# Two-layer vision transformer on 8 cores: the first attention looped by thirds of the queries instead of by heads

**Profile.** The page is one execution under the profiler, slowest core; times in us unless marked ns, Lnnn a source line. Parts: engine busy times, 40 slices in busy tenths (PEclk is TensorE's granted clock), DMA queues, the critical chain, the costliest instruction groups (busy, mean ns, idle before and its releaser), DMA issues.

```text
span 1175.1 us, 17219 instructions; the slowest of 8 cores (1165.1 to 1175.1 us)
## 1 busy us (share of the span) xinstructions
PE 947.6 (81%) x5532; PEld 740.9 (63%) x5532; DVE 938.1 (80%) x3602; ACT 672.4 (57%) x987; POOL 139.4 (12%) x259
## 2 busy tenths in 40 slices
PE   2689999999999989989889977556654348889996
PEld 2578999999889877666667755323433324555554
DVE  1389999889787968889789988789999578877751
ACT  1288888888788868767667764132222031444443
POOL 0000000000000001032222213023533040000000
PEclk9899999999999999989889999676876568888887
DMA  4222012220222112022020200100000000000000
GB/s 109 67 54 55 15 41 55 54 49 7 55 54 55 24 32 54 10 47 55 1 54 1 55 1 4 21 4 2 0 1 1 1 0 1 1 1 1 1 7 12
DMA packets 27127, 31.21 MB, mean 27 GB/s; under 512 B 15555, under 2 KB 20766, under 8 KB 27038
## 3 DMA queue, kind: packets, MB, share of 16 engines
q1 hardware_dynamic: 25734, 29.01, 11.4%
q10 hardware_dynamic: 1304, 1.11, 0.3%
HBM read 4.36 MB, written 0.52 MB: 4 GB/s over the span
## 4 chain that ended last, share of the span: by engine, by line
PE 44%; DVE 40%; ACT 5%; issue 5%; POOL 2%; SPq 2%; DMA 1%; DVEq 0%; ACTq 0%
PE ps L1438 35%; PE ps L1644 6%; DVE stage L1165 4%; DVE rings L1079 4%; DVE top L1146 3%; DVE best L1163 3%; DVE rings L1076 3%; DVE sims L1143 2%; DVE stage L1366 2%; DVE sims L1122 2%; DVE pt_rest L1093 2%; POOL stage L619 2%; ACT pt_high L692 1%; DVE top L1118 1%; ACT rings L692 1%
## 5 line engine op out<-in xcount | busy, mean ns | idle before, releaser
L1079 DVE CUSTOM_DVE_ANT_0 rings<-rings 114x1025 f32<-114x1025 f32 x144 | 177.4, 1232 | 5.0
L692 ACT ACTIVATE rings<-ps 114x1026 f32<-114x1026 f32 (+1 forms) x146 | 150.1, 1028 | 45.2 <-PE ps L1477 23.6
L790 ACT ACTIVATE rings<-rings,rowmax 114x1025 f32<-114x1025 f32 x144 | 165.1, 1146 | 10.8 <-DVE rowmax L1079 10.7
L1644 PE MATMUL ps<-ident,rings 114*114 114x114 f32 x1296 | 151.8, 263 | 10.6 <-DVE pt_rest L1093 5.5
L1644 PEld LDWEIGHTS ps<-ident,rings 114*114 114x114 f32 x1296 | 135.8, 135 | 33.7 <-issue 25.6
L1438 PE MATMUL ps<-pt_whole,v_whole 114*128 114x342 f32 x432 | 140.7, 463 | 0.0
L887 ACT ACTIVATE big<-ps 114x684 f32<-114x684 f32 (+1 forms) x108 | 75.5, 739 | 102.4 <-PE ps L1438 101.4
L1366 DVE TENSOR_REDUCE stage<-ps 114x1 f32<-114x342 f32 (+1 forms) x216 | 99.1, 507 | 35.6 <-PE ps L1438 35.5
L1076 DVE TENSOR_SCALAR rings<-rings 114x1025 f32<-114x1025 f32 x144 | 101.9, 707 | 30.9 <-ACT rings L692 29.9
L619 POOL TENSOR_TENSOR stage<-top 114x16 f32<-114x16 f32 (+5 forms) x144 | 41.0, 322 | 651.4 <-DVE top L1126 569.4
L1438 PE MATMUL ps<-k_both,q_high 128*114 128x342 f32 x432 | 112.3, 369 | 5.8 <-DMA q_rest<-kq_rest 5.8
(11 more groups left out here) (260 smaller groups left out, 1735.2 us busy)
## 6 DMA issues: line engine op xcount, KB each, us to landing
q_high<-kq_high SPq DMA_DIRECT2D x32, 256.5 KB, 4.8
q_rest<-kq_rest SPq DMA_DIRECT2D x32, 256.5 KB, 4.9
k_both<-kq_high SPq DMA_DIRECT2D x16, 256.5 KB, 3.0
k_both<-kq_rest SPq DMA_DIRECT2D x16, 256.5 KB, 3.9
base<-in_position_table SPq DMA_DIRECT2D x1, 513.0 KB
w_vo<-in_L_attn_Wv ACTq DMA_DIRECT2D x1, 512.0 KB
w_o<-in_L_attn_Wo ACTq DMA_DIRECT2D x1, 512.0 KB
routes<-in_L_ffn_W_q SPq DMA_DIRECT2D x2, 256.0 KB
```

The costliest lines, as they stand in the source:

```text
L692: return nc.scalar.activation(dst, src, ACT.Copy)
L790: nc.scalar.activation(mring[:, u % 3, 0:SEQ], mring[:, u % 3, 0:SEQ], ACT.Exp, bias=rowmax[:, u % UNITS:u % UNITS + 1], scale=-1.0, accum ...
L1079: nc.vector.tensor_tensor_reduce(out=mring[:, s % 3, 0:SEQ], in0=ring[:, s % 3, 0:SEQ], in1=mring[:, s % 3, 0:SEQ], scale=-1.0 / math.sqrt ...
L1644: last = nc.tensor.transpose(ps[0:T, at:at + T], mring[:, u % 3, T * kt:T * (kt + 1)], ident[0:T, 0:T])
```

**Starting point.**

- time, median of 3 (lowest, highest): 1185.82 us (1173.67, 1236.61)
- the profiled execution: 1176.97 us
- its span, core 5 (the other cores 1165.1 to 1168.2): 1175.1 us
- PE busy: 947.6 us, 81%
- DVE busy: 938.1 us, 80%
- ACT busy: 672.4 us, 57%
- POOL busy: 139.4 us, 12%
- DMA packets, total bytes: 27127, 31.21 MB
- last long mask pass of the stream starts: 714.29 us
- second image's first norm after the stream starts: 731.11 us
- `pt_rest` subtraction, line 1093: 88.2 us of DVE, x72
- `kq` parts to their places, median from issue to landing: 3.0 to 4.9 us

**Task.**

```python
def attn0(x):                       # 8 heads, K = 64
    q, k, v = x @ Wq, x @ Wk, x @ Wv
    scores = einsum('bqhk,bshk->hbqs', q, k) / sqrt(64)
    scores = where(scores == 0, -1e9, scores)
    att = softmax(scores)
    o = einsum('hbqs,bshd->bqhd', att, v).reshape(b, s, H * D) @ Wo + bo
    return norm(o + x) * gamma + beta

def ffn0(x):                        # product-key lookup, 8 heads, 64 keys a side
    q = x @ W_q
    sim = einsum('pbnhd,hkpd->pbnhk', q, keys)
    sx, ix = top_k(sim[0], 16); sy, iy = top_k(sim[1], 16)
    scores, pk = top_k(sx[..., :, None] + sy[..., None, :], 16)
    hid = gelu(x @ down_embed[pk])
    return (softmax(scores) * hid) @ up_embed[pk]

h = concat(cls_tok, x @ W + position)
h = h + attn0(layernorm(h))
h = h + ffn0(layernorm(h))
h = h + attn1(layernorm(h))         # one head of 128, one query row zeroed, chosen from image 0
h = h + routed_attention(layernorm(h))   # 8 heads of 16, one of three weight sets
```

**Patch.** The stream's order becomes image, third of the queries, head, tile: 24 slots (a phase) finish a third of an image's tokens in all heads. Keys and values of all eight heads of an image stay in SBUF (`k_all`, `v_all`). The keys are projected by pairs of heads, one job a third of the tokens; the first image's key jobs run three in every six slots and the values' jobs one a slot in the first phase, and the second image's from slots 56 and 58 on. The queries are projected by pairs of heads for one third at a time. The parts pass through a staging buffer of three, and then by DMA to their places.

The first image's product with the values becomes one float32 product as the second image's was, and `pt_rest` and `v_rest` are gone. The ring of copied scores has two buffers instead of three.

The norm after the attention is cut in 31 steps for each third, placed up to three a slot, and each finished third's lookup begins 12 slots after its norm. Five of the six thirds are normed in the stream, and 12 of the 18 tiles are looked up in it (9 before); 6 tiles are left for the time beside the second attention (9 before), whose nine score tiles stay as they were.

```diff
 MASKED = -1.0e9
-TOKENS_SLOT = UNITS - NT
-LOOK_SLOT = UNITS + 20
-STATS_SLOT = 11
+PHASE = 3 * H0
+PAIRS = STREAM // 6
+STATS_SLOT = 1
 RSTD_SLOT = STATS_SLOT + NT
-NORM_SLOT = 50
-SETUP_SLOTS = (37, 38, 40, 41, 46, 47)
+NORM_SLOT = 22
+TOKENS_SLOT = 33
+SETUP_SLOTS = (25, 26, 28, 29, 31, 32)
+KEY_SLOTS = (2, 4, 5)
 HIDDEN_STEP = 3
-PAIR_SLOTS = (1, 2, 4)
-MOVES = 6
-WHOLE_HEADS = range(H0, IMAGES * H0)
...
+def block_of(cc):
+    return cc // CHUNKS, cc % CHUNKS // H0, cc % H0
+def post_slot(g):
+    return PHASE * (g + 1) + 7
+def look_slot(g):
+    return post_slot(g) + 12
+def tile_slot(lt):
+    return look_slot(lt // 3) + 6 * (lt % 3)
+def post_steps(slot, place):
+    found = []
+    for g in range(GROUPS - 1):
+        k = 3 * (slot - post_slot(g)) + place
+        found += [(g, k)] if 0 <= k < POST_STEPS else []
+    return found
+LOOK_AT = (1, 2, 2, 4, 5, 5, 7, 9, 9, 10, 12, 14)
 def look_steps(slot):
-    found = []
-    for t in range(NT):
-        a, b = sim_slot(2 * t), sim_slot(2 * t + 1)
-        after = sim_slot(2 * t + 3) + 4 if t + 1 < NT else b + 9
-        at = [a + 1, a + 1, a + 2, b + 1, b + 1, b + 2, b + 3, b + 3, b + 4, b + 4, b + 6, after]
-        found += [(t, step) for step, where in enumerate(at) if where == slot]
-    return found
+    return [(lt, step) for lt in range(LOOKS_IN) for step in range(len(LOOK_AT)) if tile_slot(lt) + LOOK_AT[step] == slot]
 def look_exps(slot):
-    return [t for t in range(NT) if slot == sim_slot(2 * t + 1) + 4]
+    return [lt for lt in range(LOOKS_IN) if slot == tile_slot(lt) + 7]
...
-    jobs = [(-1, 0, "p", 0, c) for c in range(NC)] + [(-1, 0, "m", 0, c) for c in range(4)]
+    jobs = [(-1, 0, "k", 0, c) for c in range(NC)] + [(-1, 0, "q", 0, 0)] + [(-1, 0, "m", 0, c) for c in range(4)]
     for s in range(STREAM + 10):
-        head, r = s // NT, s % NT
-        second = 1 if s < UNITS else 2
-        if s >= 9 and (s - 9) % 3 == 0 and (s - 9) // 3 < ALL_CHUNKS:
-            jobs.append((s, 0, "o", (s - 9) // 3 // NC, (s - 9) // 3))
-        if head + 1 < IMAGES * H0:
-            if r in PAIR_SLOTS:
-                jobs.append((s, 0, "p", head + 1, PAIR_SLOTS.index(r)))
-            if r in (6, 7, 8):
-                jobs.append((s, second, "v", head + 1, r - 6))
-        if s < NC:
-            jobs.append((s, second, "v", 0, s))
+        if s % 3 == 0 and 0 <= s // 3 - 3 < ALL_CHUNKS:
+            jobs.append((s, 0, "o", 0, s // 3 - 3))
+        if s % 6 == 1 and s // 6 + 1 < PAIRS:
+            jobs.append((s, 0, "q", s // 6 + 1, 0))
+        if s % 6 in KEY_SLOTS:
+            if s // 6 + 1 < 4:
+                jobs.append((s, 0, "k", s // 6 + 1, KEY_SLOTS.index(s % 6)))
+            if 0 <= s // 6 - 9 < 4:
+                jobs.append((s, 0, "k", 4 + s // 6 - 9, KEY_SLOTS.index(s % 6)))
+        if s < PHASE:
+            jobs.append((s, 1, "v", s // 3, s % 3))
+        if 0 <= s - 58 < PHASE:
+            jobs.append((s, 1, "v", H0 + (s - 58) // 3, (s - 58) % 3))
         if s in SETUP_SLOTS:
             jobs.append((s, 2, "w", 0, SETUP_SLOTS.index(s)))
-        if s == TOKENS_SLOT:
-            jobs += [(s, second, "t", 0, c) for c in range(NC)]
-        if 0 <= s - (LOOK_SLOT - 4) < NC:
-            jobs.append((s, second, "x", 0, s - (LOOK_SLOT - 4)))
-        if s == LOOK_SLOT - 1:
-            jobs.append((s, second, "d", 0, 0))
-        jobs += [(s, second, "s", 0, n) for n in range(2 * NT) if sim_slot(n) == s]
+        if 0 <= s - TOKENS_SLOT < NC:
+            jobs.append((s, 1, "t", 0, s - TOKENS_SLOT))
+        for g in range(GROUPS - 1):
+            if s == look_slot(g) - 1:
+                jobs.append((s, 1, "x", 0, g))
+            if s == look_slot(g) + 1 and g < GROUPS_IN:
+                jobs.append((s, 2, "d", 0, g))
+        jobs += [(s, 1, "s", 0, 2 * lt + side) for lt in range(LOOKS_IN) for side in range(2)
+                 if s == tile_slot(lt) + 3 * side]
     return jobs
 JOBS = lookahead_jobs()
...
@@ -290,9 +315,9 @@
         rst_h = sb("rst_h", [T, 1, NT])
         mv_y = sb("mv_y", [T, NT, 2])
         rst_y = sb("rst_y", [T, 1, NT])
-        rings = sb("rings", [T, 6, SP])
-        ring = rings[:, 0:3, :]
-        mring = rings[:, 3:6, :]
+        rings = sb("rings", [T, 5, SP])
+        ring = rings[:, 0:2, :]
+        mring = rings[:, 2:5, :]
...
+        big, o = place("big", 0, [128, 17424])
+        k_all, o = place("k_all", 0, [128, H0, SP], FR)
+        v_all, o = place("v_all", o, [T, H0, NT, D])
+        q_high, o = place("q_high", o, [128, 4, CH], FR)
+        q_rest, o = place("q_rest", o, [128, 4, CH], FR)
+        pair_rest, o = place("pair_rest", o, [128, STAGED, CH], FR)
+        pair_high = nc.alloc_sbuf_tensor_at("pair_high", [128, STAGED, CH], FR, offset=nc.lookup_mloc(base_).addr)
+        pt_whole, o = place("pt_whole", o, [T, 2, NT * CH])
+        xnT_peer, o = place("xnT_peer", o, [D, SP])
         w_vT = chosen[:, 0:H0 * D].rearrange("p (h n) -> p h n", h=H0)
-        at_v = o
-        v_high, o = place("v_high", o, [T, 2, NT, D], FR)
-        v_whole, _ = place("v_whole", at_v, [T, 2, NT, D])
-        v_rest, o = place("v_rest", o, [T, 2, NT, D], FR)
-        at_pt = o
-        pt_high, o = place("pt_high", o, [T, 2, NT * CH], FR)
-        pt_whole, _ = place("pt_whole", at_pt, [T, 2, NT * CH])
-        pt_rest, o = place("pt_rest", o, [T, 2, NT * CH], FR)
         q1T = big[:, 0:SP]
         k1T = big[:, SP:2 * SP]
...
@@ -536,20 +552,38 @@
             load_late(rw2[:], r_w2)
             load_late(rb2[:], r_b2.rearrange("(a n) -> a n", a=1))
-            def move_parts(head):
-                low, high = slice(0, K0), slice(K0, 2 * K0)
-                sp.wait_ge(rest_done, splits_before(last_job("p", head)) + 1)
-                if head >= 2:
-                    sp.wait_ge(score_ps, NT * (head - 1))
-                for dst, rows, src, from_rows in ((k_both, low, kq_high, low), (k_both, high, kq_rest, low),
-                                                  (q_high, low, kq_high, high), (q_high, high, kq_high, high),
-                                                  (q_rest, low, kq_rest, high), (q_rest, high, kq_rest, high)):
-                    sp.dma_start(dst[rows, head % 2, :].bitcast(FP32),
-                                 src[from_rows, :].bitcast(FP32)).then_inc(moved, 16)
-            for head in range(IMAGES * H0):
-                move_parts(head)
+            low, high = slice(0, K0), slice(K0, 2 * K0)
+            def move(i, dst, src, from_rows):
+                n = pairs_before(i) % STAGED
+                sp.dma_start(dst.bitcast(FP32), src[from_rows, n, :].bitcast(FP32)).then_inc(moved[n], 16)
+            def move_keys(i, pair, c):
+                if pair >= 4:
+                    sp.wait_ge(score_ps, 2 * PHASE + 6 * (pair - 4) + 6)
+                for j, rows in enumerate((low, high)):
+                    to = (2 * pair % H0 + j, slice(CH * c, CH * (c + 1)))
+                    move(i, k_all[low, to[0], to[1]], pair_high, rows)
+                    move(i, k_all[high, to[0], to[1]], pair_rest, rows)
+            def move_queries(i, pair):
+                if pair >= 2:
+                    sp.wait_ge(score_ps, 6 * (pair - 1))
+                for j, rows in enumerate((low, high)):
+                    for half in (low, high):
+                        move(i, q_high[half, 2 * (pair % 2) + j, :], pair_high, rows)
+                        move(i, q_rest[half, 2 * (pair % 2) + j, :], pair_rest, rows)
+            for i, (_, _, kind, pair, c) in enumerate(JOBS):
+                if kind in "kq":
+                    sp.wait_ge(rest_done, pairs_before(i) + 1)
+                if kind == "k":
+                    move_keys(i, pair, c)
+                if kind == "q":
+                    move_queries(i, pair)
...
-                        dst = v_whole if head in WHOLE_HEADS else v_high
-                        copy(dst[:, head % 2, 3 * c:3 * c + 3, :].rearrange("p t d -> p (t d)"), bank[0:T, 0:3 * D]).then_inc(high_done, 1)
+                        if n >= H0:
+                            act.wait_ge(pv_done, 2 * H0 + n - H0 + 1)
+                        copy(v_all[:, n % H0, 3 * c:3 * c + 3, :].rearrange("p t d -> p (t d)"),
+                             bank[0:T, 0:3 * D]).then_inc(high_done, 1)
                     else:
-                        if c == 0 and head:
-                            act.wait_ge(moved, 16 * MOVES * head)
-                        copy(kq_high[:, CH * c:CH * (c + 1)], bank[:, 0:CH]).then_inc(high_done, 1)
+                        staged = pairs_before(i)
+                        if staged >= STAGED:
+                            earlier = next(k for k in range(i) if is_pair(JOBS[k]) and pairs_before(k) == staged - STAGED)
+                            act.wait_ge(moved[staged % STAGED], moved_through(earlier))
+                        copy(pair_high[:, staged % STAGED, :], bank[:, 0:CH]).then_inc(high_done, 1)
```

(217 more changed lines are left out.)

288 lines of the change are left out of this document (140 added, 148 removed).

**Forecast.** PE was taken to bound the stream before the lookup starts, with DVE nearly full beside lookup. The terms, +9 us in the stream and -36 behind it, gave -27 from 1177: 1150 us, range 1122 to 1180.

**Outcome.** Run time went up by 1.1%.

The changed kernel takes 1186.39 us (median of 4 runs, 1185.93 to 1191.24), the kernel before 1179.74 us (median of 4, 1169.32 to 1236.61). The ratio of after to before is 1.0113, 95% interval 1.0069 to 1.0156: about 1.1% slower. The ratio leaves out before's disturbed run of 1236.61, so it is larger than the quotient of the two medians. Forecast was 1150 us and faster.

The account below looks back on a forecast made before the run.

Parts of the forecast that it names:

- 36 behind the stream: After the stream: tiles without lookup -25 us, hidden tail -5, lookup's drain gone -6, together -36 us.
- 9 lost in it: In the stream: more tiles +22 us, even lookup -25, key waits and start +12; stream ends at about +9 us.
- three more tiles: In the stream: three more tiles looked up, six slots a tile and 1.2 us more a slot, +22 us.
- waits for keys and the start: First phase: key jobs needed at the next slot; three pair changes and the start cost about 3 us each, +12.
- the exchange of the products: First image: one float32 product costs PE about what three float32r do; removing pt_rest is worth almost nothing.
- the even spread of the lookup: Stream from slot 43 on: lookup beside fewer projections and without pt_rest, -25 us, mostly as heavy slots near 4.9 us.
- the forecast's strongest way to be slower: Stream: engines wait more through two-buffer ring and norm steps, 98 slots at 5.3 us, +60, about 1200 us; slower 0.11.
- Value jobs crowded in the first phase: Stream's first phase: the crowded value jobs are paid back in the second phase; no net size given.
- a tail that the last slots hide: After the stream: the last lookup's tail is hidden by the last slots of the second attention, -5 us.
- The 6 us for the drain of the lookup after the last mask pass: Between last mask pass (714.29) and norm (731.11): the wait loses the lookup's drain, -6 us.
- a norm that is gone: At the end: the third's longer chain of norm steps about balances the second norm that is gone.

**Why the prediction was wrong.**

The forecast was 27 us of gain: 36 behind the stream, less 9 lost in it. Measured by the phases of the traces it was 29.3 us of gain behind, 39.8 lost in the stream and 2.9 at its start: 13.4 slower. Term by term, in the stream with its start: three more tiles 22 forecast, 25.1 measured; waits for keys and the start 12 forecast, 10.5 measured; the exchange of the products nothing forecast, about 5 measured; the even spread of the lookup -25 forecast, and about +2 is what the others leave.

**The main cause.** The new order by itself costs more than moving three tiles of lookup into the stream gives back. The changed kernel with nine tiles looked up in the stream, as many as in the kernel before, took 1.0171 of before (1.0149 to 1.0194), about 20 us more. Its stream is 14.3 us longer (670.3 against 656.0). Of these, the exchange of the products is 4.8 (measured by itself in the kernel before). The first phase holds most of the rest: PE is idle there for 13.6 us, against 4.8 in the kernel before with the product alone exchanged, and about 7.5 us of this are waits for keys that a DMA has not landed yet. The start and what follows the stream add 2.6 and 2.5. Moving three tiles into the stream then lengthened it by 25.1 us and shortened the rest by 31.8, so that it gave back 6.8 us by the measured times: +20 - 6.8 is the 13 us that were lost.

**The step that failed: the 25 us for a lookup that is spread more evenly.** The forecast expected the slots with lookup to fall from 5.3 to 4.9 us, because the lookup is spread out beside fewer projections and without the subtraction. In the last two phases they did: 116.2 and 109.3 us against 127.6 and 124.0, 26 us less. But this was counted as a gain of the whole stream. The spread lookup now also lies in slots 48 to 95, and these take 252.4 us instead of 206.9, 5.3 us a slot: there the forecast's strongest way to be slower came true in its price, for 48 slots and not for 98, though not by the cause that it named. Of these 45.5 us, 20.1 went when the second image's key and value projections were left out; the rest, 25.4, stayed with the lookup.

What the runs showed in its place is that even spreading gains nothing. The same nine tiles leave PE idle for 38.1 us in the last four phases of the changed kernel, against 39.9 in the kernel before and 35.5 in it with the product exchanged, and PE's work over the stream is the same (618.4 us busy against 620.6 with the product exchanged). A phase with three tiles has 12.0 to 13.5 us of PE idle, and behind the first phase one without lookup has next to none (0.0 in the last phase with its tiles taken out, 0.2 in slots 24 to 47). In the last phase PE waits for this (core 4):

- 9.4 us until DVE has added a finished output out of the last PSUM bank (line 1136),
- 3.1 us until DVE has subtracted for the queries' parts out of the same bank (line 1118).

The next small job can't use the bank before that, and DVE, 97 of 109 us busy with masks and lookup, comes to these short steps late. The forecast counted DVE's and PE's work in a slot and not this one bank that ties them. That is read from the waits of the trace; no kernel with a second bank for the jobs was run.

**Value jobs crowded in the first phase, "paid back in the second"**, came true in part, and the product beside them hid it. The first phase, now with all values and keys of the first image, took 117.1 us instead of 96.4. Slots 24 to 47 took 100.8 against 101.1, which looks as if nothing came back; but with three float32r products put back in the changed kernel they took 94.2. So 6.9 us were paid back there, and the float32 product took 6.6 of them. With the second image's projections left out, PE's busy time in slots 48 to 95 fell by 22.6 us and these slots got 20.1 shorter; with its value jobs spread over 38 slots instead of 24 the time didn't fall. Jobs cost PE their work where they are.

**The price of a tile in the stream** was forecast as 6 slots of 1.2 us, 7.2 us, from the kernel before. It is 8.4. The price of a slot was not too low: in the last phase it is 4.75 us with lookup and 3.75 without, 1.0 more. But three tiles touch all 24 slots of a phase and not 18, and they cost 2.0 us in the phase ahead of it.

**The exchange of the products: right in its sum, by luck.** The forecast took the product's cost to PE and DVE's relief both as nothing. The kernel before with one float32 product in both images, and the subtraction gone, took 1176.87 us against 1173.69, ratio 1.0020 (0.9990 to 1.0049). Neither part was nothing: PE's busy time in the stream rose from 603.7 to 620.6 us and its idle time fell from 52.6 to 40.7, as it no longer waited for the subtraction (5.0 us of waits from 57 to 250 us). They nearly cancelled. In slots 24 to 47 of the changed kernel PE is idle for 0.2 us, so nothing cancels, and there the product costs 6.6 us. The changed kernel with three float32r products back stood at 1.0068 (1.0042 to 1.0095) of before, against 1.0113 (1.0069 to 1.0156), so the product is about 5 us of the loss.

**Near: the waits for keys and the start**, forecast at 12 us as three changes of a pair of heads and the start, 3 us each. PE's waits in the changed kernel, from 57 to 180 us (in all, times, longest):

```profile
PE ps L1490 <- DMA k_all<-pair_rest: 7.6, 3, 3.0
PE ps L1490 <- DVE pair_rest L1118: 6.1, 4, 1.9
```

Three waits for keys, one at each change of pair, 7.6 us in all; the first slot starts 2.9 us later. The second line wasn't forecast: the subtraction for the parts, which has to leave the last bank before the next job. The kernel before has waits of its own in this stretch, so PE's idle time in the first phase rose by only 3.4 us (10.4 to 13.8), or by 9.0 against the kernel with the product exchanged. The chain of waits in the changed kernel on core 4 shows one (start, duration, what):

```profile
106.50 0.94 PE ps L1490 x6
...
108.39 0.46 ACT pair_high L726
...
108.94 0.53 DVE pair_rest L1118
...
109.48 0.46 SPq L560
...
109.99 0.60 SPq L560
...
110.63 0.60 SPq L560
...
111.27 2.13 DMA k_all<-pair_rest
...
113.64 1.18 PE ps L1490 x6
```

ACT begins to copy the last key job out at 108.39, and the scores that need it start at 113.64. The copy, the subtraction, the issues on SyncE's queue at 0.6 us each and a landing of 2.13 us don't fit in the rest of one slot. The keys' waits were not removed in any run. The Trainium skill, DMA: Bandwidth & Descriptors, section "Anatomy of one DMA — SWDGE (gpsimd) path", gives about 2.0 us of fixed cost for a DMA issued from GpSimd; the landing here, of a DMA issued from SyncE, is near it.

**Behind the stream** 36 us were forecast, 29.3 came. The three tiles were sized about right: 31.8 measured, where 25 for the tiles and 5 for a tail that the last slots hide were forecast. In the changed kernel the row maxima of the last slots of the second attention, without lookup, start 8.1, 8.1 and 5.3 us apart, where 7 was estimated. The 6 us for the drain of the lookup after the last mask pass were wrong: from that pass to the first norm it took 17.7 us (759.2 to 776.9) against 16.8 before. Before, the lookup was the last to end there, but the last heads' products had ended only 3.6 us ahead of the norm (ACT's copy of them at 727.5, the norm at 731.1). Now these products end last, 15.2 us after the mask pass instead of 13.2, as the chain shows:

```profile
767.58 0.47 ACT oT L726
...
768.70 5.20 PE ps L1490 x18
773.92 0.46 ACT oT L726
774.39 1.28 ACT L776
775.69 0.59 ACT hexp L776
...
776.93 0.60 DVE stats L1088 x3
...
795.48 1.99 PE ps L1529 x9
```

From that norm to the transposes at 795.48 it takes 18.6 us, against 15.9 before (731.1 to 747.0): the last third's norm is a chain of 31 dependent steps, many of 0.17 us, where the forecast let it cancel against a norm that is gone.

**The named way to be slower:** engines that wait for one another more, through the two score buffers and the norm steps. The kernel before with two score buffers took 1173.66 us against 1173.69, ratio 0.9997 (0.9981 to 1.0012), so the ring costs nothing there; three buffers in the changed kernel were not run. The norm steps were not taken out by themselves, but the first third's run in slots 31 to 41, and in slots 24 to 47 PE is idle for 0.2 us: without lookup beside them they hold nothing up.

What stays open is the price of a tile in the stream of the kernel before, which no run measured by taking tiles out; that the even spread brought nothing rests on PE's idle time and on the differences above. About 2 us of the 14.3 have no account.

**What to carry to other kernels.**

When a change moves jobs between stages, write for every stage what each engine gains and loses, and sum over all stages: a stage that gets lighter is only half of the entry. Beside the work of each engine, look for what ties them: here one PSUM bank that PE fills for small jobs and DVE empties left PE idle for 12.5 us in each phase where DVE was busy with lookup and no projections lay beside it. Work moved from behind a loop into it is worth the difference of its two prices; take the price inside against slots without it as they will be after the change (3.7 us here; with 4.1 taken for it, 9 to 14 us were expected from taking three tiles out of the stream, and 25.1 came). When two steps of a forecast are each taken as nothing, test them apart: here they were +17 us of work and -12 us of waiting. Operands that pass through a copy, a subtraction and a DMA need to be made more than one slot ahead (5.3 us from the start of the copy to the first score here, in slots of 4 to 5 us).

**What the runs showed of the hardware.**

A float32 matmul of 342 columns is issued as two passes whose starts are 287 ns apart at the full granted clock; a float32r one takes 157 ns. Six of the first distances, three products of 574 ns, are 1.72 us and nine of the second 1.41, and yet exchanging one for the other in half of all slots moved the kernel by 0.2%, as the float32r version had PE wait for a subtraction on DVE that the other doesn't need (in a window of 100 us PE was busy for 95.51 and DVE for 94.63 with it, 100.00 and 59.74 without). The Trainium skill, TensorE: Matmul & The Clock Gate, section "Back-to-back issue gap", has N / 2.4 + 2.5 ns as the gap of an isolated single matmul at 2.4 GHz, 145 ns for 342 columns as an estimate; the trace's 157 ns for float32r is 8% above it.

The copies from the staging buffer, a third as large as before, land in 2.1 to 2.2 us instead of 3.0 to 4.9, but there are three times as many issues (288 against 96) and each holds SyncE's queue for 0.6 us.

The granted clock is lower where the lookup is: it is 0.93 to 0.94 in the last two phases of the stream in both kernels, and 1.00 in the last phase of the changed kernel once its tiles are taken out, where PE is never idle.
